# A first layer in fp32r triples, and a new order of the side jobs in two attention layers

## The chip, the cores and the metric

The kernel runs on one core of a Trainium2 chip. Its time is device microseconds of one execution, and lower is better. Matrix products run on TensorE (PE in the rows, its weight loads PEld), the rest on VectorE (DVE), ScalarE (ACT) and GpSimd (POOL); SyncE (SP) issues most of the transfers. PE writes only to the eight banks of PSUM, and the other engines carry results from there to SBUF.

## The reference

Six layers in a row work on a tensor of 4 images, 512 channels and 16 x 16 pixels. The change touches the first layer and both attention layers; the row recursion between them, two mixture-of-experts layers and a dense layer stay as they are.

```
# layer 0, per image, xf: 512 channels x 256 pixels
q = w1 @ xf + b1;  k = w2 @ xf + b2          # 64 rows each
v = w3 @ xf + b3                             # 512 rows
attn = softmax(q.T @ k, axis=-1)             # 256 x 256
x = alpha * (v @ attn.T) + x
# attention of layers 2 and 3, 4 images of 256 tokens, 16 heads of 32
xn = layernorm(t);  q, k, v = xn @ Wq, xn @ Wk, xn @ Wv
w = softmax(q @ k.T / sqrt(32))              # layer 3: causal
t = t + (w @ v) @ Wo + bo
```

## The kernel before

Everything is one program with a hand-written order per engine; semaphores tie the engines together, so what stands behind a waiting instruction on its engine waits too.

**The number format.** A plain fp32 product is one call, which shows as two records in the trace. Most of the kernel uses triples instead: an operand is split into a high part (ACT copies it to the type fp32r) and a low part (the full value less the high part, a subtraction on DVE or POOL), and `parted` gives three fp32r products, high x high, high x low and low x high, into one PSUM sum. Before the change the first layer alone uses plain fp32.

**First layer (L617 to L654 on PE).** Channels lie on the partitions, in four chunks of 128 (`XTK`, the input x). PE makes q and k for all 1024 pixels as two maps of 64 rows (L621: 4 chunks x 2 maps x 2 halves), then the values of eight blocks of 128 pixels (`product` at L609, 4 chunks each); after the second block come the scores of all images. DVE copies each block of values out (L1302) and takes the maxima, ACT takes the exponentials, DVE scales them (`p_0`), PE flips them (`flip`, L613), ACT copies the flipped ones out (L1035), and PE mixes them with the values, chunk by chunk (L609 again, 128 x 256). DVE adds the result to x (L1319, L1323). The row recursion (L667) begins when the first chunks are done.

**Attention (layers 2 and 3, same code, `attention`).** An image has eight units of work, each one row block of one group of heads. They are taken in pairs (u, u+1). For each pair PE flips the weights of unit u (L613), makes the scores of the next pair (`scores`, L736; in layer 3 a causal mask ahead of it, L730), flips unit u+1 and mixes both with the values (`mixes`, L768). DVE takes the maxima of the scores (`tops`, L1433), ACT the exponentials (`exps`, L1085), DVE scales them (`weights`, L1444), and ACT copies flipped weights out (L1094).

Between these stand side jobs, most of them for the next image b+1: the norm's rows are flipped (`rows_flip`) into columns, which ACT copies as the high part (`columns`, L1068; in layer 3 first scaled by four small instructions, L1064) and DVE as the low part (`columns_low`, L1413) into the one buffer `xnt`; then four `maps` make q and k (DVE carries q out, L1420, and ACT k, L1074), two `values` make v, and `project` is the output projection, whose sum DVE adds to the residual (L1455). All side jobs share PSUM bank 7, so each waits until the one ahead has been carried out. `job(b, n)` and `job_after(b, n)` set the order on PE, `rest(b, n)` on DVE: units 0 and 1 flip rows, units 2 to 5 make the maps, 6 and 7 the values; the second projection of the image before stands behind unit 1's flips, and the first of this image behind unit 5. `stats` and `norm` of image b+2 lie on DVE among them; in layer 3 `stats` first adds two gathered rows (L1373).

Of the kernel before, what the change touches and what calls it, by code (L numbers as in the profile page):

```python
# [34 lines left out]
P = 128  # L35
# [78 lines left out]
def build(nc, a):  # L114
    ctx = ExitStack()
    with ctx:
# [26 lines left out]
        gidx = sb("gidx", [P, 4], I32)  # L143
        stat = sb("stat", [P, 6])
# [32 lines left out]
        w1_0, w2_0 = chunks(WC[:, 0:KC * CR]), chunks(WC[:, KC * CR:2 * KC * CR])  # L177
        w3_0 = chunks(WC[:, 512:512 + KC * D])
# [6 lines left out]
        pt_0 = WAB[:, 8192:8192 + 2 * T].rearrange("p (b j i) -> p b j i", b=B, j=2)  # L185

        xnt = [chunks(XE[:, 1024 * m:1024 * m + 1024]) for m in range(2)]
# [82 lines left out]
        dve_own, pool_own, tick = sem("dve_own"), sem("pool_own"), sem("tick")  # L270
        l0_qk, l0_qk_out, l0_v, l0_v_out, l0_s, l0_nm, l0_e, l0_p, l0_t, l0_t_out, l0_o = (sem("l0_" + n) for n in (
# [90 lines left out]
        def _(sp):  # L362
            sp.dma_start(w1_0, a["w1"].rearrange("(k p) n -> p k n", p=P)).then_inc(ld_qk, 16)
            sp.dma_start(w2_0, a["w2"].rearrange("(k p) n -> p k n", p=P)).then_inc(ld_qk, 16)
# [3 lines left out]
            sp.dma_start(w3_0, a["w3"].rearrange("(k p) n -> p k n", p=P)).then_inc(ld_l0, 16)  # L368
            sp.dma_start(CST[:, :], a["const"]).then_inc(ld_const, 16)
            sp.dma_start(SMA[:, :], a["small"]).then_inc(ld_const, 16)  # L370
            sp.dma_start(wc_1, a["wc"].rearrange("(k p) n -> p k n", p=P)).then_inc(ld_l1, 16)
# [3 lines left out]
            sp.dma_start(OB[:, :], a["ob2"].partition_broadcast(P)).then_inc(ld_a2, 16)  # L375
            sp.dma_start(base_d, a["base_d"].rearrange("(k p) n -> p k n", p=P)).then_inc(ld_base, 16)
# [228 lines left out]
        def _(pe):  # L605
# [10 lines left out]
            pe.wait_ge(ld_qk, 32)  # L616
            for k in range(KC):  # L617
                pe.wait_ge(ld_x[k], 16)
                for m, w in enumerate((w1_0, w2_0)):
                    for n in range(2):  # L620
                        last = nc.tensor.matmul(PS[0:CR, 2 * m + n, :], w[:, k, :], XTK[:, k, 512 * n:512 * n + 512],  # L621
                                                start=k == 0, stop=k == KC - 1)
                        if k == KC - 1:
                            last.then_inc(l0_qk, 1)
            pe.wait_ge(ld_l0, 16)
            for n in range(NT):
# [8 lines left out]
                if n >= 4:  # L635
                    pe.wait_ge(l0_v_out, n - 3)
                product(PS[:, 4 + n % 4, :],
                        [(XTK[:, k, P * n:P * n + P], w3_0[:, k, :]) for k in range(KC)]).then_inc(l0_v, 1)

            pe.wait_ge(ld_const, 32)  # L640
# [9 lines left out]
            for c in range(KC):  # L650
                for b in range(B):
                    last = product(PS[:, 2 * c + b // 2, PIX * (b % 2):PIX * (b % 2) + PIX],
                                   [(R[:, 2 * b + j, P * c:P * c + P], pt_0[:, b, j, :]) for j in range(2)])
                last.then_inc(l0_o, 1)  # L654
# [29 lines left out]
            def parted(high, low):  # L684

                return [(high[0], high[1]), (high[0], low[1]), (low[0], high[1])]

            def attention(l):
# [16 lines left out]
                def maps(b, w, pair, bank):  # L705

                    for h in range(2):
                        g = 2 * pair + h
                        last = product(PS[:, bank, PIX * h:PIX * h + PIX], [one for k in range(KC) for one in parted(
                            (w(0, k, g), xnt[0][:, k, :]), (w(1, k, g), xnt[1][:, k, :]))])  # L710
                    last.then_inc(s["qk"], 1)

                def values(b, t, bank):
                    tok = slice(P * t, P * t + P)
                    product(PS[:, bank, :], [one for k in range(KC) for one in parted(
                        (xnt[0][:, k, tok], A["v"](0, k)), (xnt[1][:, k, tok], A["v"](1, k)))]).then_inc(s["v"], 1)
# [39 lines left out]
                def mixes(u):  # L756
# [3 lines left out]
                    if g == 0:  # L760
                        pe.wait_ge(s["cl"], HEAD + 2 * b + t)
                    for f in range(2):
# [16 lines left out]
                def job(b, n):  # L779

                    nxt = b + 1 < b0 + B
                    if n == 0 and nxt:
                        pe.wait_ge(s["ve"], HEAD + 2 * b + 2)
                        rows_flip(b + 1, 0, 7)
                    if n == 1 and nxt:
                        pe.wait_ge(s["xl"], HEAD + 2 * b + 3)
                        pe.wait_ge(s["res"], HEAD + 2 * b)
                        rows_flip(b + 1, 1, 7)
                    if n == 2 and nxt:
                        pe.wait_ge(s["xl"], HEAD + 2 * b + 4)  # L790
# [4 lines left out]
                    if n == 4 and nxt:  # L795
                        pe.wait_ge(s["qe"], HEAD + 2 * b + 4)
                        maps(b + 1, A["k"], 0, 7)
                    if n == 5 and nxt:
                        pe.wait_ge(s["ke"], HEAD + 2 * b + 3)
                        maps(b + 1, A["k"], 1, 7)  # L800
                    if n == 6 and nxt:
                        pe.wait_ge(s["res"], HEAD + 2 * b + 1)
                        values(b + 1, 0, 7)
                    if n == 7 and nxt:
                        pe.wait_ge(s["ve"], HEAD + 2 * b + 3)
                        values(b + 1, 1, 7)

                def job_after(b, n):

                    nxt = b + 1 < b0 + B  # L810
                    if n == 0 and b > b0:
# [1048 lines left out]
```

## Time and profile before

| what | value |
|---|---|
| time, median of 3 runs | 1932.68 us (1931.63 to 1936.42) |
| profiled execution, its time | 1937.91 us |
| its span in the trace | 1936.1 us |
| PE, PEld busy | 89%, 74% of the span |
| DVE, ACT, POOL busy | 51%, 39%, 18% |
| mean granted clock | 0.945 of full speed |

The profiled execution is 5.2 us above the median. The 1.8 us between its time and its span lie around the span. PE carries the chain of work that ended last for 76% of the span. First layer: 0 to 72.6 us; row recursion: to 186.5; attention of layer 2: to about 403; attention of layer 3: about 948 to 1182.

### The profile page before, as it was taken

How to read it: one execution, taken by the hardware profiler on the slowest of the kernel's cores; microseconds unless marked ns; L12 is line 12 of the kernel's file. 1: busy time of each engine (PE TensorE's matmuls, PEld its weight loads, DVE VectorE, ACT ScalarE, POOL GpSimd, SP SyncE). 2: the span in 40 equal slices, each digit the busy share in tenths (PEclk: the TensorE clock that was granted, in tenths of full speed). 3: DMA queues.
4: the chain of work that ended last, by engine and by line, in shares of the span. 5: the costliest groups of instructions: out<-in, count | busy, mean ns of one | idle time of the engine just before them, and what ended most of it. 6: DMA issues, size and time to landing. Idle time of an engine off the chain costs nothing.

```text
span 1936.1 us, 32495 instructions
## 1 busy us (share of the span) xinstructions
PE 1718.2 (89%) x9980; PEld 1432.5 (74%) x9981; DVE 996.1 (51%) x1841; ACT 752.5 (39%) x1587; POOL 349.5 (18%) x418
## 2 busy tenths in 40 slices
PE   8999799889989999999478884999899998999982
PEld 3898677668768888888366763888688787898871
DVE  2233666654644436455466565344553635455665
ACT  1230355633333324334235554444333224344451
POOL 0030200000301213132221105000000432334430
PEclk9999899999999999999689996999999999999995
DMA  6000000120054324454400021000500025355666
GB/s 242 0 0 0 1 1 2 66 76 1 1 196 153 129 110 152 162 208 161 174 1 1 1 110 65 1 0 1 222 1 1 1 55 171 135 177 178 209 205 228
DMA packets 75416, 174.14 MB, mean 90 GB/s; under 512 B 16288, under 2 KB 22592, under 8 KB 69696
## 3 DMA queue, kind: packets, MB, share of 16 engines
q1 hardware_dynamic: 64064, 141.45, 20.6%
q0 software_dynamic: 11264, 31.53, 4.8%
q8 instruction: 54, 0.88, 0.2%
q14 instruction: 34, 0.28, 0.1%
HBM read 150.87 MB, written 22.08 MB: 89 GB/s over the span
## 4 chain that ended last, share of the span: by engine, by line
PE 76%; DVE 12%; ACT 4%; DMA 3%; issue 3%; POOL 1%; DVEq 0%; SPq 0%; POOLq 0%; ACTq 0%
PE PS L609 25%; PE PS L952 17%; PE PS L972 9%; PE PS L914 9%; PE PS L667 6%; PE PS L613 5%; PE PS L736 2%; ACT SC L1085 2%; DVE mx L1433 2%; DVE R L1373 2%; PE PS L768 1%; DMA WC<-in_e_gu 1%; PE PS L621 1%; DVE SC L1524 1%; DVE WE L1719 1%
## 5 line engine op out<-in xcount | busy, mean ns | idle before, releaser
L952 PE MATMUL PS<-WE,XE 128*128 128x512 f32 (+1 forms) x1944 | 398.4, 362 | 8.4 <-DVE WE L1719 7.3
L952 PEld LDWEIGHTS PS<-WE,XE 128*128 128x128 f32 x1944 | 340.8, 190 | 49.9 <-issue 8.5
L609 PE MATMUL PS<-XH,GU 128*128 128x512 f32 x864 | 280.9, 394 | 12.8 <-DVE XL L1531 9.6
L613 PE MATMUL PS<-CST,SC 128*128 128x128 f32 (+2 forms) x1149 | 178.2, 293 | 90.1 <-DVE SC L1408 27.4
L613 PEld LDWEIGHTS PS<-CST,SC 128*128 128x128 f32 (+2 forms) x1149 | 143.0, 150 | 127.5 <-issue 40.4
L972 PE MATMUL PS<-WE,XE 128*128 128x512 f32 (+1 forms) x855 | 215.0, 403 | 12.6 <-DVE WE L1719 7.0
L1719 DVE TENSOR_TENSOR WE<-WC,WE 128x704 fp32r<-128x704 f32 (+2 forms) x144 | 191.7, 1371 | 64.6 <-ACT WE L1207 43.0
L914 PE MATMUL PS<-DN,HID 128*128 128x512 f32 x840 | 202.3, 390 | 3.4 <-DVE HID L1703 3.2
L609 PEld LDWEIGHTS PS<-XH,GU 128*128 128x128 f32 x864 | 164.5, 190 | 48.9 <-DVE XL L1531 9.9
L972 PEld LDWEIGHTS PS<-WE,XE 128*128 128x128 f32 (+1 forms) x855 | 158.4, 191 | 46.5 <-DVE WE L1719 7.7
L914 PEld LDWEIGHTS PS<-DN,HID 128*128 128x128 f32 x840 | 157.3, 188 | 37.4 <-DVE HID L1703 5.0
L609 PE MATMUL PS<-XL,GU 128*128 128x512 f32 x432 | 169.9, 393 | 0.0
L1085 ACT ACTIVATE SC<-PS,nm 128x256 f32<-128x256 f32 (+1 forms) x256 | 111.6, 461 | 63.3 <-DVE nm L1434 63.3
L1223 ACT ACTIVATE SC<-PS 128x512 f32<-128x512 f32 (+1 forms) x81 | 40.9, 531 | 221.4 <-PE PS L952 220.0
L1740 DVE TENSOR_TENSOR SC<-PS,SC 128x512 f32<-128x512 f32 (+1 forms) x81 | 47.4, 607 | 148.4 <-ACT SC L1223 147.0
L1207 ACT ACTIVATE WE<-WC 128x704 fp32r<-128x704 f32 (+1 forms) x96 | 106.8, 1161 | 41.5 <-PE PS L952 21.4
L609 PE MATMUL PS<-XE,WE 128*128 128x256 f32 x640 | 102.7, 296 | 13.1 <-DVE WAB L1420 6.9
L667 PE MATMUL PS<-XT,WC 128*128 x960 | 111.2, 276 | 2.1 <-DVE XT L1340 0.4
L667 PEld LDWEIGHTS PS<-XT,WC 128*128 128x128 f32 x960 | 109.6, 192 | 3.9 <-issue 3.6
L609 PEld LDWEIGHTS PS<-XE,WE 128*128 128x128 f32 x640 | 91.0, 200 | 21.1 <-DVE WAB L1420 8.4
L1703 DVE TENSOR_TENSOR HID<-SC,HID 128x512 fp32r<-128x512 f32 x70 | 48.5, 692 | 105.4 <-ACT HID L1194 105.3
L537 POOL DMA_INDIRECT slot_dst<-choice,H x48 | 53.4, 1112 | 245.7 <-DVE H L1624 231.7
(219 smaller groups left out, 2320.0 us busy)
## 6 DMA issues: line engine op xcount, KB each, us to landing
WC<-in_e_gu SPq DMA_DIRECT2D x16, 2048.0 KB, 8.4
WC<-in_e_gu SPq DMA_DIRECT2D x32, 704.0 KB, 4.3
WC<-in_e_d SPq DMA_DIRECT2D x16, 1024.0 KB, 7.3
WC<-in_e_d SPq DMA_DIRECT2D x16, 512.0 KB, 4.1
WAB<-ytok SPq DMA_DIRECT2D x8, 1024.0 KB, 12.5
WAB<-in_s_w SPq DMA_DIRECT2D x1, 5632.0 KB, 16.2
WAB<-in_base_gu SPq DMA_DIRECT2D x4, 1024.0 KB, 6.0
xrows<-SC SPq DMA_DIRECT2D x16, 256.0 KB, 2.5
```

Source lines behind the costliest of these rows:

```text
L537: nc.gpsimd.indirect_dma_start(out=slot_dst[l], out_offset=bass.IndirectOffsetOnAxis(ap=posi[:, t, j:j + 1], axis=0), in_=choice[:, j, t:t ...
L609: last = nc.tensor.matmul(out, lhsT, rhs, start=n == 0, stop=n == len(pairs) - 1)
L613: return nc.tensor.transpose(out, src, ident if ident_ is None else ident_)
L667: mm = nc.tensor.matmul(PS[:, o, 0:B * WW], wc_1[:, k, P * o:P * o + P], XT5[:, k, :, bass.ds(h, 1), :], start=k == 0, stop=k == KC - 1, s ...
L914: last = nc.tensor.matmul(PS[:, 4 + i, :], lhsT, rhs, start=f == 0 and n == 0, stop=f == nf - 1 and n == 2)
L952: last = nc.tensor.matmul(PS[:, 2 * blk + part, 0:bw], lhsT, rhs, start=k == 0 and m == 0, stop=k == KC - 1 and m == 2)
L972: last = nc.tensor.matmul(PS[:, 7, :], lhsT, rhs, start=m == 0 and p == 0, stop=m == 1 and p == len(pairs) - 1)
L1085: last = nc.scalar.activation(PR[:, n % 2, h, 0:w], two_banks(n)[:, h, 0:w], ACT.Exp, bias=nm[:, c:c + 1], scale=SCALE, accum_out=sums[:, ...
L1207: nc.scalar.activation(e_gu[l][0][:, 2 * h + k, :], e_in[l][h][:, k, :], ACT.Copy).then_inc(s[f"hi{h}"], 1)
L1703: v.tensor_tensor(hid_l[c % 2], hid[:, c % 2, :], hid_h[c % 2].bitcast(F32), ALU.subtract).then_inc(s["hl"], 1)
L1719: v.tensor_tensor(dst, full, high.bitcast(F32), ALU.subtract).then_inc(s[name], 1)
L1740: v.tensor_tensor(h_e[:, blk, 0:bw], PS[:, 2 * blk + 1, 0:bw], sg_e[:, blk, 0:bw], ALU.mult).then_inc(s["hh"], 1)
```

## The change

1. First layer: w1 and w2 are loaded side by side, and one map of 128 rows makes q and k at once. All products but the scores become fp32r triples. ACT makes the high parts of w1/w2, x, w3, the values and the flipped weights, DVE the low parts. The load of `base_d` on SP moves behind the mixing, since its place now holds parts of the first layer; a small transfer of b2 to the upper partitions is added.
2. Attention: `xnt` becomes two buffers, by the image's parity. Rows of image b+2 are flipped in slots of image b; those of the second image are flipped ahead of the loop. Where units had `job` and `job_after`, each pair now has three slots: 0 behind the scores, 1 behind the second flips, 2 behind the mixes. Both projections move ahead of the other jobs of their pair.

The core of the diff:

```
-            for k in range(KC):
-                pe.wait_ge(ld_x[k], 16)
-                for m, w in enumerate((w1_0, w2_0)):
-                    for n in range(2):
-                        last = nc.tensor.matmul(PS[0:CR, 2 * m + n, :], w[:, k, :], XTK[:, k, 512 * n:512 * n + 512],
...
+            for k in range(KC):
+                pe.wait_ge(l0_xl, k + 1)
+                if k == 0:
+                    pe.wait_ge(l0_wl, 1)
+                for n in range(2):
+                    at = slice(512 * n, 512 * n + 512)
+                    for m, (lhsT, rhs) in enumerate(parted((w12[0][:, k, :], x[0][:, k, at]), (w12[1][:, k, :], x[1][:, k, at]))):
+                        last = nc.tensor.matmul(PS[:, n, :], lhsT, rhs, start=k == 0 and m == 0, stop=k == KC - 1 and m == 2)
...
+                def of_pair(b, pair, slot):
+
+                    nxt, next2 = b + 1 < b0 + B, b + 2 < b0 + B
+                    if (pair, slot) == (0, 0) and b > b0:
+                        pe.wait_ge(s["xl"], HEAD + min(2 * b + 4, 2 * (b0 + B)))
                         pe.wait_ge(s["ve"], HEAD + 2 * b + 2)
+                        project(b - 1, 1)
+                    if (pair, slot) == (0, 1) and nxt:
+                        pe.wait_ge(s["xl"], HEAD + 2 * b + 4)
+                        pe.wait_ge(s["ve"], HEAD + 2 * b + 2)
                         pe.wait_ge(s["res"], HEAD + 2 * b)
                         maps(b + 1, A["q"], 0, 7)
-                    if n == 3 and nxt:
+                    if (pair, slot) == (1, 0) and nxt:
                         pe.wait_ge(s["qe"], HEAD + 2 * b + 3)
                         maps(b + 1, A["q"], 1, 7)
...
+                    if (pair, slot) == (1, 1) and nxt:
                         pe.wait_ge(s["qe"], HEAD + 2 * b + 4)
                         maps(b + 1, A["k"], 0, 7)
...
+                    if (pair, slot) == (2, 0) and nxt:
...
+                    if (pair, slot) == (2, 1):
...
                         project(b, 0)
+                    if (pair, slot) == (2, 2) and next2:
+                        pe.wait_ge(s["res"], HEAD + 2 * b + 1)
+                        rows_flip(b + 2, 0, 7)
+                    if (pair, slot) == (3, 0) and nxt:
...
+                        values(b + 1, 0, 7)
+                    if (pair, slot) == (3, 1) and nxt:
+                        pe.wait_ge(s["ve"], HEAD + 2 * b + 3)
+                        values(b + 1, 1, 7)
+                    if (pair, slot) == (3, 2) and next2:
+                        pe.wait_ge(s["ve"], HEAD + 2 * b + 4)
+                        rows_flip(b + 2, 1, 7)
...
+                def rest(b, pair, slot):
+
+                    nxt, next2, last = b + 1 < b0 + B, b + 2 < b0 + B, b == b0 + B - 1
+                    if next2 and pair in (0, 1) and slot == 0:
+                        stats(b + 2, pair)
+                    if next2 and pair in (1, 2) and slot == 1:
+                        norm(b + 2, pair - 1)
+                    if (pair, slot) == (0, 0) and b > b0:
                         residual(b - 1, 1)
+                    if nxt and (pair, slot) == (0, 1):
+                        queries_out(b + 1, 0, 7)
```

ACT in the first layer, from its table load to the branch into the row recursion, before (H is `q_0`, `k_0` and `p_0`, WAB the flipped weights):

```order
L1026 ACT_TABLE_LOAD
L1026 ACTIVATE H<-PS,SMA 64x512 x4
L1030 ACTIVATE H,sums<-PS,nm 128x256 x8
L1035 ACTIVATE WAB<-PS 128x512 x4
L1037 UNCONDITIONAL_BRANCH
```

And the same stretch of the change, up to the last copy (WE and WCR hold the parts, SCR the values' high parts, b_high the moved b2):

```order
L1041 ACT_TABLE_LOAD
L1041 ACTIVATE WE<-WC 128x512
L1045 ACTIVATE WE<-XT 128x1024 x4
L1049 ACTIVATE WE<-WC 128x512 x4
L1053 ACTIVATE H<-PS,SMA 64x512
L1054 ACTIVATE H<-PS,b_high 64x512
L1053 ACTIVATE H<-PS,SMA 64x512
L1054 ACTIVATE H<-PS,b_high 64x512
L1060 ACTIVATE SCR<-PS 128x512 x3
L1065 ACTIVATE H,sums<-PS,nm 128x256 x8
L1060 ACTIVATE SCR<-PS 128x512 x5
L1071 ACTIVATE WCR<-PS 128x512 x4
```

Nine copies now stand ahead of the q and k that ACT carries out, and the eight values that DVE copied pass through ACT, five of them behind the exponentials.

PE at the start of layer 2's attention, from the first values ahead of the loop, before (L736 are scores, L613 flips):

```order
L609 MATMUL PS<-WE,XE 128x512 x12
L736 MATMUL PS<-XT,WAB 128x256 x8
L609 MATMUL PS<-WE,XE 128x512 x12
L613 MATMUL PS<-CST,SC 128x128 x8
L736 MATMUL PS<-XT,WAB 128x256 x8
L613 MATMUL PS<-CST,SC 128x128 x16
```

And of the change, up to the first map of q for the second image (L618, WCR is the second buffer of `xnt`):

```order
L618 MATMUL PS<-WE,XE 128x512 x12
L752 MATMUL PS<-XT,WAB 128x256 x8
L618 MATMUL PS<-WE,XE 128x512 x12
L622 MATMUL PS<-CST,SC 128x128 x16
L752 MATMUL PS<-XT,WAB 128x256 x8
L622 MATMUL PS<-CST,SC 128x128 x8
L618 MATMUL PS<-WCR,WE 128x256 x24
```

The eight row flips of the second image stand ahead of the first scores of the loop, and the map follows the first pair's second flips; before, a mix, another unit's flips and scores came first.

DVE where the second image of layer 2 begins, before, from the low part of the context (L1413 is the columns' low part, L1455 the residual):

```order
L1449 TENSOR_TENSOR ctxT_low<-PS,SCR 128x512
L1433 TENSOR_REDUCE mx<-PS 128x2x2
L1434 TENSOR_SCALAR nm<-mx 128x2x2
L1433 TENSOR_REDUCE mx<-PS 128x2x2
L1434 TENSOR_SCALAR nm<-mx 128x2x2
L1413 TENSOR_TENSOR XE<-PS,XE 128x4x128
L1455 TENSOR_TENSOR R<-PS,R 128x512
```

And of the change, from the same instruction (L1456 and L1457 are `stats`, L1516 the residual):

```order
L1510 TENSOR_TENSOR ctxT_low<-PS,SCR 128x512
L1501 RECIPROCAL rinv<-sums 128x2x2
L1505 TENSOR_SCALAR SC<-SC,rinv 128x256 x4
L1494 TENSOR_REDUCE mx<-PS 128x2x2
L1495 TENSOR_SCALAR nm<-mx 128x2x2
L1494 TENSOR_REDUCE mx<-PS 128x2x2
L1495 TENSOR_SCALAR nm<-mx 128x2x2
L1456 BN_STATS stat<-R 128x6
L1457 BN_AGGR mv<-stat 128x2
L1516 TENSOR_TENSOR R<-PS,R 128x512
```

The columns are gone from here; the weights stand behind the context now, and `stats` of two images on stands ahead of the residual.

## Rows read from the trace of the kernel before

**Rows 1.** Windows by stage: length, busy time per engine, granted clock, DMA.
```profile
186.50:233.58 47.08, 36.26 (x272) 31.28 (x272) 26.21 (x54) 16.80 (x50) 8.43 (x12) 0.86 0.00 1
233.58:280.84 47.26, 42.97 (x412) 35.54 (x409) 31.02 (x76) 27.26 (x88) 4.12 (x6) 0.96 0.01 1
...
327.92:362.23 34.31, 33.93 (x336) 28.95 (x333) 21.49 (x53) 20.35 (x66) 0.00 (x0) 1.00 0.09 29
...
948.00:1004.99 56.99, 32.65 (x225) 26.53 (x225) 32.88 (x66) 18.95 (x63) 15.80 (x32) 0.71 0.14 53
1004.99:1056.28 51.29, 42.80 (x380) 35.13 (x376) 32.12 (x80) 26.74 (x96) 8.12 (x16) 0.93 0.00 1
```

**Rows 2.** Timeline of PE, first layer: start us, us, line, shape, records.
```profile
6.53 16.86 PE L621 MATMUL PS<-XT,WC 128*64 128x512 f32 x32 [6.53 <-DMA XT<-in_x]
...
23.32 7.13 PE L609 MATMUL PS<-WC,XT 128*128 128x512 f32 x16
...
30.38 3.72 PE L609 MATMUL PS<-H 64*128 64x256 f32 x16
...
34.03 20.87 PE L609 MATMUL PS<-WC,XT 128*128 128x512 f32 x48
...
55.77 1.94 PE L613 MATMUL PS<-CST,H 128*128 128x128 f32 x16 [0.88 <-DVE R L1302]
...
58.56 14.08 PE L609 MATMUL PS<-WAB,R 128*128 128x256 f32 x64 [0.84 <-ACT WAB L1035]
```

**Rows 3.** Line 366, which loads x: issues, then time to landing.
```profile
L366 SPq DMA_DIRECT2D XT<-in_x x4: 499/507/507, 1.8 to 3.4; - x4
...
DMA to landing us min/median/max: 4.6/5.9/7.1
```

**Rows 4.** Groups by line and shape: busy us, mean ns, idle before.
```profile
L1045 ACT ACTIVATE WE<-WAB 128x1024 fp32r<-128x1024 f32 x8 | 7.7, 1042 | 0.0
...
L1392 DVE TENSOR_TENSOR WCR<-WC,WE 128x1024 fp32r<-128x1024 f32 x4 | 4.6, 1220 | 0.0
...
L1302 DVE COPY R<-PS 128x512 f32<-128x512 f32 x8 | 5.5, 692 | 26.8 <-PE PS L609 26.8
...
L1035 ACT ACTIVATE WAB<-PS 128x512 f32<-128x512 f32 x4 | 2.1, 602 | 16.0 <-PE PS L613 16.0
...
L1433 DVE TENSOR_REDUCE mx<-PS 128x4 f32<-128x1024 f32 x16 | 19.5, 1222 | 1.7 <-PE PS L736 1.7
```

**Rows 5.** Chain of waits: start us, us, what.
```profile
238.30 3.13 PE PS L609 x24
...
252.90 3.00 PE PS L609 x12
...
271.18 4.62 PE PS L609 x12
275.80 0.83 issue
...
427.40 2.72 PE PS L914 x12
```

**Rows 6.** Timeline of PE, attention of layer 2: start us, us, wait ahead.
```profile
222.80 1.07 PE L613 MATMUL PS<-CST,SC 128*128 128x128 f32 x8 [2.62 <-DVE WAB L1426]
...
271.18 0.73 PE L609 MATMUL PS<-WE,SCR 128*128 128x512 f32 x2 [1.98 <-DVE XE L1413]
```

**Rows 7.** Timeline of PE and DVE, attention of layer 3.
```profile
990.19 1.09 PE L613 MATMUL PS<-CST,SC 128*128 128x128 f32 x4 [5.32 <-DVE WAB L1428]
...
1007.76 1.53 DVE L1373 SCALAR_TENSOR_TENSOR R<-WAB,wk,R 128x512 f32<-128x512 f32 x2
...
1011.21 0.50 PE L609 MATMUL PS<-XE,WE 128*128 128x256 f32 x2 [2.32 <-DVE WAB L1420]
...
1045.27 0.51 PE L609 MATMUL PS<-WE,SCR 128*128 128x512 f32 x1 [2.55 <-DVE XE L1413]
...
1054.67 0.61 PE L730 MATMUL PS<-causalb,identb 128*128 128x256 bf16 x4 [2.49 <-ACT SC L1085]
```

More of the change, by code:

```diff
@@ L184, in build @@
         p_0 = chunks(H[:, 2 * T:4 * T], NT)
-        pt_0 = WAB[:, 8192:8192 + 2 * T].rearrange("p (b j i) -> p b j i", b=B, j=2)
-        xnt = [chunks(XE[:, 1024 * m:1024 * m + 1024]) for m in range(2)]
+        pt_p = [part.rearrange("p (b j i) -> p b j i", b=B, j=2) for part in (WCR[:, 4608:6656], WE[:, 8192:10240])]
+        xnt = {l: [[chunks(part[:, 1024 * m:1024 * m + 1024]) for m in range(2)] for part in (XE[:, 0:2048], other)]
+               for l, other in ((2, WCR[:, 1024:3072]), (3, WE[:, 2 * HALF - 3072:2 * HALF - 1024]))}
         kT = [chunks(XT[:, 2048 + 1024 * u:3072 + 1024 * u]) for u in range(2)]
@@ L613, in flip, with parted @@
                 return nc.tensor.transpose(out, src, ident if ident_ is None else ident_)
[L616 removed]
+            def parted(high, low):
+                return [(high[0], high[1]), (high[0], low[1]), (low[0], high[1])]
+            w12, w3, x = ([chunks(part) for part in parts] for parts in (w12_p, w3_p, x_p))
             for k in range(KC):
[L618 to L625 removed]
+                pe.wait_ge(l0_xl, k + 1)
[5 more added lines that the diff above has]
+                        last = nc.tensor.matmul(PS[:, n, :], lhsT, rhs, start=k == 0 and m == 0, stop=k == KC - 1 and m == 2)
+                    if k == KC - 1:
+                        last.then_inc(l0_qk, 1)
             for n in range(NT):
@@ L636, in _ @@
                     pe.wait_ge(l0_v_out, n - 3)
-                product(PS[:, 4 + n % 4, :],
-                        [(XTK[:, k, P * n:P * n + P], w3_0[:, k, :]) for k in range(KC)]).then_inc(l0_v, 1)
-            pe.wait_ge(ld_const, 32)
+                tok = slice(P * n, P * n + P)
+                for k in range(KC):
+                    if n == 0:
+                        pe.wait_ge(l0_wl, k + 2)
+                    for m, (lhsT, rhs) in enumerate(parted((x[0][:, k, tok], w3[0][:, k, :]), (x[1][:, k, tok], w3[1][:, k, :]))):
+                        last = nc.tensor.matmul(PS[:, 4 + n % 4, :], lhsT, rhs, start=k == 0 and m == 0, stop=k == KC - 1 and m == 2)
+                last.then_inc(l0_v, 1)
+            pe.wait_ge(ld_const, 48)
             pe.wait_ge(l0_p, 1)
@@ L651, in _ @@
                 for b in range(B):
-                    last = product(PS[:, 2 * c + b // 2, PIX * (b % 2):PIX * (b % 2) + PIX],
-                                   [(R[:, 2 * b + j, P * c:P * c + P], pt_0[:, b, j, :]) for j in range(2)])
+                    last = product(PS[:, 2 * c + b // 2, PIX * (b % 2):PIX * (b % 2) + PIX], [one for j in range(2) for one in parted(
+                        *((v_p[m][:, 2 * b + j, P * c:P * c + P], pt_p[m][:, b, j, :]) for m in range(2)))])
                 last.then_inc(l0_o, 1)
@@ L1290, in _, with less @@
             v = nc.vector
-            dve.wait_ge(ld_const, 32)
+            def less(dst, full, high):
+                return v.tensor_tensor(dst, full, high.bitcast(F32), ALU.subtract)
+            dve.wait_ge(l0_wh, 1)
+            less(w12_p[1], w12_0, w12_p[0]).then_inc(l0_wl, 1)
+            for k in range(KC):
+                at = slice(T * k, T * k + T)
+                dve.wait_ge(l0_xh, k + 1)
+                less(x_p[1][:, at], XT[:, at], x_p[0][:, at]).then_inc(l0_xl, 1)
+            for k in range(KC):
+                at = slice(D * k, D * k + D)
+                dve.wait_ge(l0_wh, k + 2)
+                less(w3_p[1][:, at], w3_0[:, at], w3_p[0][:, at]).then_inc(l0_wl, 1)
+            dve.wait_ge(ld_const, 48)
             dve.wait_ge(made, 2)
@@ L1312, in _ @@
             v.tensor_tensor(p_0, p_0, rinv[:, 0:NT].unsqueeze(2).to_broadcast([P, NT, PIX]), ALU.mult).then_inc(l0_p, 1)
-            values_out(5, NT)
+            values_low(3, NT)
+            for b in range(B):
+                dve.wait_ge(l0_th, b + 1)
+                less(pt_p[1][:, b, :, :].rearrange("p j i -> p (j i)"), PS[:, 4 + b, :],
+                     pt_p[0][:, b, :, :].rearrange("p j i -> p (j i)")).then_inc(l0_t_out, 1)
             for c in range(KC):
```

174 lines of the change are left out of this document (90 added, 84 removed).

## Prediction, before the change was run

> **What bounds the kernel now.** I read the page first: PE is busy 89% of the span and carries three quarters of the chain, so PE's own work and PE's waits set the time. Then I cut the span into stages [rows 1]. The reader is to see three kinds of stage there. In the last window of layer 2 with maps and without row flips (327.92 to 362.23) PE is busy 33.93 of 34.31 us at full clock: there only fewer products help. In an image with row flips (233.58 to 280.84) it is busy 42.97 of 47.26 us at a granted clock of 0.96, so some 4.3 us are waits and about 2 are lost to the clock; layer 3's image (1004.99 to 1056.28) leaves 8.5 us idle and has 0.93. At the start of each attention PE is idle for 11 us of 47 and for 24 of 57.
>
> Third came PE's timeline in the first layer [rows 2]. Its groups stand nearly end to end, so PE's products are the layer's length: 72.6 us. Fourth, the timelines of the waits in attention [rows 6, 7]: PE waits 1.98 us in layer 2 and 2.55 us in layer 3 for the low part of the columns, with a projection queued behind that wait, and in layer 3 another 2.49 us for exponentials, since ACT made the columns ahead of them. Last, the chain [rows 5] says what such a wait costs beyond itself: a projection of 12 products takes 3.00 us where PE came from work, and 4.62 us right behind the 1.98 us wait. Its products then run at 1.2 instead of 2.4 GHz for part of the way.
>
> **The first layer, step by step.** A plain fp32 product of 128 x 512 is two records of 0.435 us (48 in 20.87) [rows 2], 0.87 us. An fp32r product of this shape takes 0.227 us (12 in 2.72) [rows 5], a triple 0.68. So a triple costs 0.78 of the plain product, and joining q and k halves their number.
>
> - Start. The first chunk of x lands at 1.8 + 4.6 = 6.4 us, the last at 3.4 + 7.1 = 10.5 [rows 3]. Each must now be copied on ACT (1.04 us) and subtracted on DVE (1.22) [rows 4] before PE may use it, so PE begins at 8.7 instead of 6.5. The later chunks come 1.2 us apart, faster than PE needs them.
> - q and k: 24 products x 0.227 = 5.4 us. Before, 32 records took 16.86 where 32 x 0.435 = 13.9 would do: the first 6 us ran at half rate, which cost 3 us. I keep these 3: done at 8.7 + 8.4 = 17.1.
> - The four chunks of w3 are split meanwhile: ACT is through with x at 11.6, and needs 4 x 0.6, DVE 4 x 0.7. That is hidden as long as w3, the transfer behind x, lands by about 13.7; each later us is one us of waiting at the first values.
> - Values: 32 triples, 21.8 us, for 28.0 (7.13 + 20.87). Scores stay 3.7.
> - Behind the last values stood 0.88 us for a copy; now a copy of 0.6 and a subtraction of 0.7 follow each other: 1.5. The flips stay 1.9. Behind them stood 0.84 us; the last subtraction comes on top, and DVE's four follow in a queue: 2.1. These two are PE idle, so the price with cover gone is all of it. Five of the eight values pass ACT only behind the exponentials, and DVE scales in between; PE has five values (13.6 us) queued in that time, which covers it.
> - Mixing: 96 products of 128 x 256 at about 0.125 us (24 in 3.13 or somewhat less) [rows 5] are 12.0 us, for 14.08 [rows 2].
>
> The sum is 17.1 + 21.8 + 3.7 + 1.5 + 1.9 + 2.1 + 12.0 = 60.1 us against 72.6: **12.5 us less**. The ends: 14 if the half-rate start shrinks and the mixes reach 0.12; 9 if they begin at half rate behind the two idle stretches (1.5 more) and w3 is 2 us late. The row recursion behind it, the added small transfer and the later load of `base_d` cost nothing: the recursion is a chain of its own, and `base_d` is first read some 340 us later, with nothing but that stage's loads behind it on SP.
>
> **Attention of layer 2.** No product goes away; only waits can. I played the four in-order queues through with the rows' durations.
>
> - Start. PE idles 2.62 us before the loop's first flips [rows 6]. The next image's row flips, 1.1 us, move into that gap and are free. Two column copies (0.6 each) now stand on ACT ahead of the second unit's exponentials, so the next scores come some 1.4 us later. Then, with no projection to do in the first pair, the first map follows at once, about 228 instead of 233.6. What the old order had done by then (a mix, flips, scores) follows behind it, so the second q map begins near 235 instead of 238.3 [rows 5]: 3 us.
> - At the turn of an image. Gone are the 1.98 us wait, its 1.6 us of half clock and the 0.83 us behind the projection: 4.4 us. The projection now needs context, high and low part only, about 1.4 us behind the last mixes, while PE has row flips, flips and scores to do (2.6 us). But on DVE the order behind the context is: weights (1.3), two maxima (2 x 1.22 and their scaling, 2.8), `stats` of two images on (0.9), and then the residual (0.7 at 128 x 512, like the copy) [rows 4]. Bank 7 is free only then. By my count PE stands 1.9 us there before the first q map, where `stats` is done, and 1.0 where it is not; 0.6 more at the first k map, whose bank waits for q behind `stats`; 0.8 at the projection of slot 1, which waits for ACT to carry k out; 0.3 at the second values. That is about 3.1 to 3.6 us given back per image.
> - So 47.2 us become about 46 in two images, 1.2 us each, if half of the new waits also halve the clock. With the start: **5.5 us**. Both ends: 2 if all new waits are followed by half clock, 9 if the waits fill up with work.
>
> **Attention of layer 3.** The same, with dearer pieces: columns take five instructions on ACT, about 2.1 us, `stats` adds two gathered rows (1.53 more) [rows 7].
>
> - Start. PE idles 5.32 us before the first flips [rows 7]. The row flips fall into it. But both column copies share one buffer, so ACT does one, waits for DVE, does the other, and only then makes the second exponentials: the scores of the loop wait about 4 us, near 995. The first q map starts near 998 instead of 1004.99; 2.7 us of the old order's work is still to do then. Gain 4 us.
> - At the turn: gone are 2.55 + 0.83 + 2.49 us and some 1.3 of half clock, 7.2. New are about 1.9 at the projection (ACT's columns stand ahead of the context's copy), 2.6 at the first q map where residual waits behind the gathered `stats`, 2.8 at the first k map for the same reason (2.32 of this existed before, at the second q map [rows 7]), and 0.7 each at k and at the values. Without half clock an image shrinks from 51.3 to 49.5; with it behind the three long waits it is no shorter. I take 0.5 us for each of two images.
>
> Together **5 us**, between -1 and 10. The last image of each layer has no side jobs but projections, and its end is a chain through maxima and exponentials: no change.
>
> **The sum.** 12.5 + 5.5 + 5 = 23 us off the profiled execution's 1937.9 gives 1914.9. That execution stands 5.2 us above the median of the runs, so the median should go from 1932.7 to **about 1910**. Of the forecast, more than half rests on the first layer, whose prices are rows of the trace; the attention part is a small difference of larger sums.
>
> **The rule of the skill that speaks against it.** The row: after 1.98 us without a matmul, in a stretch of flips, mixes and scores, the next projection takes 4.62 us instead of 3.00 [rows 5, 6]. The Trainium skill, "TensorE: Matmul & The Clock Gate", Part 1, has it that half clock is the default and only sustained activity lifts it, so that a gap brings the array back to it. By that rule every wait I moved could cost its 1.3 to 1.6 us again; the trace so far agrees for the waits named. That makes the first rival.
>
> **The rivals.**
>
> 1. *The waits move and the clock follows.* About eight new waits of 2 to 3 us (three at q maps, four at k maps, the rest at projections) halve the clock after each: 8 x 1.3 = 10 us, and attention gives nothing. For it speak [rows 5, 7], against it that some of the new waits stand behind a projection or a map, where PE had been busy at full rate. Time: 1932.7 - 12.5 = 1920.
> 2. *Attention gives more.* The count above may be too strict on DVE, which is busy only 31 of 47 us [rows 1]. If the new waits shrink to half, layer 2 gives 9 and layer 3 10 us: 1932.7 - 31.5 = 1901.
> 3. *Slower.* Bank 7 becomes one serial chain at the start of each image: context, projection, residual, q map, q out, next map. It decides from the point where the six image starts lose 29 us more than I count (the 23 and the 6 that can be told), nearly 5 us each. If both the residual and the carrying out of q waited behind a second gathered `stats`, 2.5 us each, that is 6 x 5 = 30 more and 1940. Against it: PE has 7 us of flips, mixes and scores between these jobs.
> 4. *The first layer doesn't pay.* If splitting on ACT and DVE were late throughout, 1.2 us for each of eight values, the layer would give 3 us instead of 12.5, and the whole 1919. Against it: DVE is idle for most of the layer.
>
> **Chances and range.** A measurement of this kernel can hardly tell less than 0.3%, 5.8 us, from no change. The forecast, 1904 to 1916, has 0.58; rival 1 has 0.18 and rival 4 0.05, both about 1916 to 1924; rival 2 has 0.13, 1895 to 1904; rival 3 has 0.03, and 0.03 is left for no change that can be measured. 1900 to 1921 leaves out half of rival 2, a part of rivals 1 and 4, and the rest above: 2 in 10. Faster 0.93, same 0.04, slower 0.03.
>
> **What would show it.** First layer: PE's first product near 8.7, last mix near 60; values at 0.227 us a product; 1.5 and 2 us idle around the flips. Attention: no wait for the columns' low part ahead of a projection; the first q map near 5 us earlier from the layer's start; new waits of PE for the residual (first q map) and for q carried out (first k map), larger in layer 3. I am wrong if the first layer ends later than 64 us, if the period of an image in layer 2 stays at 47 us or falls under 44, or if the clock in layer 3's images falls below 0.93.

## The result and the profile after

The changed kernel takes **1899.2 us** (median of 4 runs, 1898.0 to 1900.6) against 1933.6 for the kernel before (4 runs, 1931.6 to 1936.4): a ratio of 0.982, interval 0.981 to 0.983, 34 us less. The forecast was 1910, with a range of 1900 to 1921, so the time lies just below the range. The direction and the first layer came as forecast; attention gave more than twice what the forecast had for it.

The profiled execution of the changed kernel spans 1896.1 us; its granted clock is 0.952 (0.945 before). First its windows by stage, in the columns of [rows 1]: the first layer, layer 2's start, two images of layer 2 from first q map to first q map, layer 3's start and two of its images.

```profile
0.00:59.81 59.81, 47.23 (x248) 39.94 (x250) 26.10 (x38) 22.65 (x46) 3.14 (x12) 1.00 0.45 161
...
172.07:211.07 39.00, 30.82 (x216) 27.18 (x217) 22.53 (x43) 11.14 (x31) 8.45 (x12) 0.87 0.00 1
211.07:255.77 44.70, 41.51 (x410) 34.65 (x409) 32.28 (x80) 29.86 (x99) 4.83 (x8) 0.99 0.01 1
255.77:300.20 44.43, 42.12 (x415) 35.32 (x416) 30.06 (x75) 26.91 (x89) 3.74 (x5) 1.00 0.01 1
918.00:968.08 50.08, 27.30 (x184) 23.30 (x185) 29.90 (x53) 14.83 (x43) 15.84 (x32) 0.70 0.18 65
968.08:1017.10 49.02, 40.14 (x379) 33.37 (x377) 34.18 (x90) 29.93 (x114) 7.81 (x18) 0.99 0.00 1
1017.10:1066.33 49.23, 42.57 (x376) 35.80 (x377) 28.54 (x77) 25.05 (x89) 6.81 (x15) 0.93 0.00 1
```

Against [rows 1]: an image of layer 2 went from 47.26 to 44.70 us and its clock from 0.96 to 0.99; one of layer 3 from 51.29 to 49.02 and 49.23, its clock from 0.93 to 0.99 and 0.93.

The chain of the changed kernel in the first layer (start us, length, engine, line, records; L637 is the q-k map, L656 the values, L622 the flips, L618 scores and mixes) answers to [rows 2]:

```profile
9.18 7.83 PE PS L637 x24
17.01 5.55 PE PS L656 x24
22.56 3.65 PE PS L618 x16
26.21 16.86 PE PS L656 x72
...
44.56 0.65 PE PS L622 x4
...
48.40 11.58 PE PS L618 x96
```

The recursion's first product starts at 59.8 us instead of 72.5. In attention, PE's waits from the first q map of layer 2's third image to the next one (first list: what PE waited for, us in total, times, longest) and in two images of layer 3 (second list):

```profile
PE PS L618 <- DVE R L1516: 2.3, 2, 1.6
PE PS L618 <- ACT XT L1110: 0.7, 1, 0.7
PE PS L618 <- DVE WAB L1481: 0.6, 1, 0.6
PE PS L618 <- DVE WAB L1487: 0.2, 1, 0.2
PE PS L618 <- DVE ctxT_low L1510: 0.2, 1, 0.2
```

```profile
PE PS L618 <- DVE WAB L1481: 5.3, 2, 2.7
PE PS L618 <- DVE ctxT_low L1510: 4.3, 2, 2.1
PE PS L618 <- DVE H L1516: 2.7, 2, 2.3
PE PS L618 <- DVE XE L1474: 1.0, 1, 1.0
PE PS L618 <- DVE WE L1474: 1.0, 1, 1.0
PE PS L618 <- ACT XT L1110: 0.8, 2, 0.4
PE PS L622 <- DVE SC L1505: 0.4, 1, 0.4
```

L1516 is the residual (in layer 2 it writes R, in layer 3 H), L1481 the carrying out of q, L1110 that of k, L1510 the context's low part, L1474 the columns' low part. (In both lists the waits for the residual are those at two turns: 1.6 and 0.7 in layer 2, 2.3 and 0.4 in layer 3.) The wait of [rows 6, 7] for the columns ahead of a projection is gone; the new waits that the forecast named are there.

For the stages I take marks that stand at the same place in both orders: DVE's first `stats` of a layer, the end of each image's last mixes, and the start of the layer's last residual. The table has two kernels for each part of the code, since the first two experiments below each keep one half of the change. Microseconds:

| stretch | old code | new code | forecast |
|---|---|---|---|
| start to layer 2's first stats | 192.7, 189.3 | 176.6, 176.8 | -12.5 |
| layer 2, first stats to the end of image 1 | 72.9, 72.8 | 71.0, 71.0 | -3 |
| layer 2, image 2 | 47.2, 46.9 | 44.5, 44.5 | -1.2 |
| layer 2, image 3 | 46.5, 45.0 | 42.4, 42.3 | -1.2 |
| layer 2, image 4, to the last residual | 38.7, 37.9 | 35.0, 35.0 | 0 |
| layer 3, first stats to the end of image 1 | 89.9, 90.3 | 86.7, 86.8 | -4 |
| layer 3, image 2 | 51.3, 51.2 | 51.0, 51.0 | -0.5 |
| layer 3, image 3 | 47.8, 48.0 | 42.5, 42.5 | -0.5 |
| layer 3, image 4, to the last residual | 38.3, 38.4 | 33.9, 34.0 | 0 |

The first line needs a word. Up to the last mix, the same old code took 72.5 us in the execution of before and 70.7 in the second, since its start ran longer or shorter at half rate; the new code took 59.8 and 60.1. From there to the token flips it was 114.0 us in both old ones and 112.3 in both new ones, which the last experiment takes up; and the token flips took 5.4 us in the one execution of before and 3.7 in all others. So 12.6 us of the first line stand in either comparison, 1.7 of them in the recursion, and up to 3.5 more are that execution's. The layers give 11.2 and 13.4 (means of both columns): 37 us, against 34 (32 to 37) by the runs.

### The profile page after: what moved, and what is told of

It is laid out like the page before. It is cut to its first block, busy times and chain, and to the rows that moved or that the text cites. A ratio compares the mean times of both kernels' runs of the same rounds, so it can differ in the third digit from the quotient of the medians.

```text
span 1896.1 us, 32638 instructions
## 1 busy us (share of the span) xinstructions
PE 1685.9 (89%) x10036; PEld 1429.8 (75%) x10037; DVE 1001.3 (53%) x1854; ACT 762.7 (40%) x1604; POOL 348.3 (18%) x418
## 4 chain that ended last, share of the span: by engine, by line
PE 74%; DVE 15%; ACT 4%; DMA 3%; issue 2%; POOL 1%; SPq 0%; DVEq 0%; POOLq 0%; ACTq 0%
PE PS L618 23%; PE PS L970 18%; PE PS L990 10%; PE PS L932 9%; PE PS L686 6%; PE PS L622 4%; DVE mx L1494 2%; DVE R L1432 2%; DVE SC L1505 1%; ACT SC L1121 1%; PE PS L656 1%; PE PS L786 1%; DVE SC L1589 1%; PE PS L752 1%; DVE XL L1596 1%
## 5 line engine op out<-in xcount | busy, mean ns | idle before, releaser
L618 PE MATMUL PS<-XH,GU 128*128 128x512 f32 x864 | 280.3, 393 | 15.5 <-DVE XL L1596 9.6
L622 PE MATMUL PS<-CST,SC 128*128 128x128 f32 (+2 forms) x1149 | 174.2, 289 | 80.9 <-DVE SC L1468 26.7
L622 PEld LDWEIGHTS PS<-CST,SC 128*128 128x128 f32 (+2 forms) x1149 | 140.2, 147 | 114.9 <-issue 32.3
L618 PEld LDWEIGHTS PS<-XH,GU 128*128 128x128 f32 x864 | 163.7, 190 | 51.4 <-DVE XL L1596 9.9
L618 PE MATMUL PS<-XL,GU 128*128 128x512 f32 x432 | 169.5, 392 | 0.0
L618 PEld LDWEIGHTS PS<-XL,GU 128*128 128x128 f32 x432 | 82.0, 190 | 16.8
L1817 DVE COPY SC<-PS 128x512 f32<-128x512 f32 x60 | 41.4, 689 | 100.5 <-PE PS L990 100.5
```

The source lines that it names most:

```text
L618: last = nc.tensor.matmul(out, lhsT, rhs, start=n == 0, stop=n == len(pairs) - 1)
L622: return nc.tensor.transpose(out, src, ident if ident_ is None else ident_)
```

## The experiments

**The two halves apart.** One kernel has the new first layer and the old attention.

> The first layer as changed (one q-k map, triples, base_d loaded late), attention as before. Theory (the two parts are independent): the first layer ends near 59.8 us and the images of attention keep their 47.2 and 51.3 us; time 1918 to 1921, 13 to 16 us under the kernel before, the upper figure if the row recursion keeps its 114 us, the lower if it shrinks to 112.3 as in the changed kernel. Rival (the first layer gave most of the 34 us by some later effect): under 1912.

1925.9 us against 1935.0, ratio 0.995 (0.993 to 0.997): 9 us less, between 6 and 13. That is less than the 13 to 16 expected; in its profile, the first stats stand at 176.8 as in the changed kernel, and attention keeps its old lengths (table, second figures of the old code). Its five runs lie between 1920.6 and 1927.2, the profiled one at 1922.9; why the median shows less than the stages do, no trace tells. The other kernel has the old first layer and the new attention.

> Attention as changed, the first layer as before. Theory: from the medians 34.4 less 13 to 16 remain, so 1912 to 1915; the stages of the two profiled executions add up to 25.7 us for attention, which would give 1908. Image of layer 2 near 44.6 us, of layer 3 near 49.1. Rival (the parts need each other, or the forecast's 10.5 us for attention was right and the rest is a difference between executions): 1923. The row recursion stays at 114 us if it was the first layer that changed it.

1911.9 us, ratio 0.988 (0.986 to 0.990): 23 us less. The halves add up to 32 of the 34 us, and their stages are those of the table. So neither half needs the other, and the attention half is the larger. Inside that half, the second buffer, the earlier row flips and the three slots were not run apart; the next experiment moves one projection alone.

**The first projection of the last image.** The forecast had "no change" for the last image of a layer. The edit:

```
-                    if (pair, slot) == (2, 1):
+                    if (pair, slot) == (2, 1 if nxt else 2):
```

> The changed kernel, but in the last image of each attention layer the first projection stands behind the mixes again instead of ahead of them. Theory (the last images gained because that projection fills a wait of PE): PE waits 2.2 us again ahead of the mixes and the projection runs at half clock, so about 3 us more for each of two layers, 1905. Rival (the last images gained by the order on ACT and DVE alone): within 1 us of 1899.

1904.2 us, 5 more than the changed kernel. The last image grew from 35.0 to 36.2 us in layer 2 and from 33.9 to 39.2 in layer 3. The kernel before in layer 3, at the mixes of the third pair (in the last bracket the wait ahead of them):

```profile
1162.70 0.42 PE L768 MATMUL PS<-SC,WAB 128*32 128x128 f32 x2 [2.69 <-ACT WAB L1094]
```

This kernel there, the mixes in the timeline and the projection behind them in the chain:

```profile
1122.72 0.43 PE L786 MATMUL PS<-SC,WAB 128*32 128x128 f32 x2 [3.04 <-ACT WAB L1130]
```

```profile
1124.65 4.83 PE PS L618 x12
```

and the same place in the changed kernel:

```profile
1123.84 0.30 PE L786 MATMUL PS<-SC,WAB 128*32 128x128 f32 x2 [0.25 <-ACT WAB L1130]
```

With the projection ahead of the mixes PE waits 0.25 us there; with it behind them, 3.04, and the projection then takes 4.83 us instead of some 3. For layer 3 this is more than the whole gain (old code 38.3). In layer 2 it is 1.2 of 2.9 to 3.7 us; there the projection took 3.0 us behind the same 3.04 us wait, and 4.6 in both kernels with the old code. With these 1.6 us the moved projection would account for 2.8 there. What decides between 3.0 and 4.6 was not tried.

**DVE's order at the turn of an image.** The edit puts the residual and the second carrying out of q ahead of `stats` and `norm`:

```
+                    if (pair, slot) == (0, 0) and b > b0:
+                        residual(b - 1, 1)
+                    if nxt and (pair, slot) == (1, 0):
+                        queries_out(b + 1, 1, 7)
                     if next2 and pair in (0, 1) and slot == 0:
                         stats(b + 2, pair)
...
-                    if (pair, slot) == (0, 0) and b > b0:
-                        residual(b - 1, 1)
...
-                    if nxt and (pair, slot) == (1, 0):
-                        queries_out(b + 1, 1, 7)
```

> The changed kernel, with DVE doing the residual and the carrying out of q ahead of stats instead of behind them. Theory (PE's new waits at the first q map and the first k map are DVE's order, and cost what they last plus the half clock where it follows): layer 2 gains 0.9 and 2 x 0.6, layer 3 gains 2.2 + 1.5 and 2 x 2.6 + 1.5, together 12 at most; taking that a third of it comes back as other waits, 1899 to 1887, middle 1891. Rival (the waits only move, since stats then stand ahead of the weights of the next unit): 1897 or more.

1886.8 us, ratio to before 0.975 (0.973 to 0.978), 12 less than the changed kernel. Layer 2 is 2.6 us shorter and layer 3 8.4 (from first stats to last residual: 192.8 to 190.2, 214.1 to 205.7). The expected third did not come back. PE's waits in the two images of layer 3 (lines as above):

```profile
PE PS L618 <- DVE ctxT_low L1510: 4.3, 2, 2.1
PE PS L746 <- ACT SC L1121: 3.5, 1, 3.5
PE PS L618 <- DVE WAB L1481: 1.1, 2, 0.5
PE PS L618 <- DVE WE L1474: 1.0, 1, 1.0
PE PS L618 <- DVE XE L1474: 1.0, 1, 1.0
PE PS L618 <- DVE H L1516: 0.9, 2, 0.4
```

The 5.3 us for q became 1.1, and the 2.7 for the residual 0.9: most of those new waits was DVE's order. Image 2 of layer 3 went from 51.0 to 44.1 us: some 4 of waits, and 3.0 since the two maps that had run at half clock in it take 3.1 us again. (The 3.5 us stand ahead of the first image in both kernels.)

**A longer wait, and the clock.** In layer 2 both `stats` now go ahead of the residual:

```
                     if next2 and pair in (0, 1) and slot == 0:
-                        stats(b + 2, pair)
+                        if l == 3:
+                            stats(b + 2, pair)
+                        elif pair == 0:
+                            stats(b + 2, 0)
+                            stats(b + 2, 1)
```

> The changed kernel, but in layer 2 DVE does both stats of an image in the slot where it did the first, ahead of the residual. The wait at the first q map of the third image grows from 1.6 to 2.5 us, the one at the first k map (0.64) goes. Theory (a wait costs what it lasts; half clock follows only some): the stretch between the residuals on either side of that turn, 25.6 us, becomes 25.9 (0.9 more, 0.6 less), and the map behind the wait keeps 3.1 us. Rival (the clock falls behind every wait of this length, as the forecast's first rival had it): the map takes 4.6 us and the stretch 27.4.

PE's timeline at the first q map, in the changed kernel and in this one:

```profile
255.77 3.10 PE L618 MATMUL PS<-XE,WE 128*128 128x256 f32 x24 [1.60 <-DVE R L1516]
```

```profile
254.90 4.50 PE L618 MATMUL PS<-XE,WE 128*128 128x256 f32 x24 [2.53 <-DVE R L1516]
```

The wait came out as expected, 2.53 us, and the map behind it at half clock: the rival's case. Between the residuals on either side the stretch is 26.4 us (25.6 in the changed kernel): 1.4 for the clock less the 0.6 saved later. Neither figure of the expectation for it fits, since the added wait itself falls ahead of the first mark, where 18.9 us became 19.9; the two together are 1.8 longer, near 0.9 + 1.4 - 0.6. (1902.2 us in two runs, 3 above the changed kernel.)

**What joining and splitting gave in the first layer.** One kernel makes the joined map of plain fp32 products, the other makes two maps of triples.

```
-                    for m, (lhsT, rhs) in enumerate(parted((w12[0][:, k, :], x[0][:, k, at]), (w12[1][:, k, :], x[1][:, k, at]))):
-                        last = nc.tensor.matmul(PS[:, n, :], lhsT, rhs, start=k == 0 and m == 0, stop=k == KC - 1 and m == 2)
+                    last = nc.tensor.matmul(PS[:, n, :], chunks(w12_0)[:, k, :], XTK[:, k, at], start=k == 0, stop=k == KC - 1)
```

> The changed kernel, but the joined q-k map as plain fp32 products on x and w1, w2 as loaded; values and mixes stay triples. Theory (joining gave most of what q and k gained, triples little; the map no longer waits for the split): PE starts at 6.5 us, 8 products of 0.87 us and 3 us of half rate end at 16.5, against 16.9; the values wait for the split no longer than before; the first layer ends within 1 us of 59.8 and the time is within 2 us of the changed kernel. Rival (the triples matter here too, or the split comes late for the values without the map ahead of it): the first layer ends after 62.

1898.4 us (1896.9 to 1899.0), the same as the changed kernel within 1 us. Its chain (L636 the joined map, 8 products in 16 records):

```profile
6.54 9.48 PE PS L636 x16
...
47.41 13.11 PE PS L618 x96
```

The map starts 2.6 us earlier and ends at 16.0 instead of 17.0. The layer ends at 60.4, since the mixes behind the same 1.90 us of idle PE now take 13.1 us instead of 11.6. So for q and k triples give nothing on balance; joining does, as the next kernel shows. The two maps:

```
-                for n in range(2):
-                    at = slice(512 * n, 512 * n + 512)
+                for i in range(4):
+                    at, of = slice(512 * (i % 2), 512 * (i % 2) + 512), slice(CR * (i // 2), CR * (i // 2) + CR)
```

> The changed kernel, but q and k as two maps of 64 columns in triples, as the two plain maps were. Theory (a product costs by its 512 rows streamed, not by its 64 or 128 columns): 24 more products of 0.227 us, the first layer ends 5.5 us later, at 65.3. Rival (narrow products are cheaper, or the start hides them): under 62.

```profile
8.60 12.66 PE PS L637 x48
```

The layer ends at 64.0 us, 4.2 later: 5.6 for the 24 products, less 0.6 for an earlier start and 0.8 for a shorter spell at half rate (12.66 is 48 x 0.234 and 1.4; 7.83 is 24 x 0.234 and 2.2). And the time is 1904.2 us in two runs, 5 more. So a product with 64 outputs took as long as one with 128, 0.234 us for the 512 columns that it streams.

**Layer 3's columns behind the context.** On top of stats last:

```
+                    if next2 and n == 7 and l == 3:
+                        context_high(b, 1)
                     if next2 and n in (5, 7):
...
+                        if l == 3 and nxt:
+                            pe.wait_ge(s["col"], HEAD + min(2 * (b - b0) + 4, 2 * B))
```

(and the same order for the context's low part on DVE, the same semaphore ahead of the first values).

> The kernel with stats last, and in layer 3 two more things: at the turn of an image ACT and DVE take the context ahead of the second column copy, and PE waits only for ACT to have read bank 7, not for the columns' low part, ahead of that projection and of the first values. Theory (these are waits of 2.1 and 1.0 us that stand on PE's path twice): the wait at the projection falls to 0.5, at the values to 0, so 2 x 2.6 = 5 us less than with stats last, 1882. Rival (the column copies then come late for the next exponentials, or for the following q map): no gain, 1887 or more.

1883.3 us, ratio to before 0.974 (0.971 to 0.976), the fastest here. The interval overlaps that of stats last; layer 3 tells them apart: 201.2 us instead of 205.7, 4.5 less. Its longest waits in layer 3's images:

```profile
PE PS L746 <- ACT SC L1126: 3.5, 1, 3.5
PE PS L618 <- DVE H L1523: 2.4, 2, 1.2
PE PS L618 <- DVE WAB L1496: 1.3, 2, 0.6
```

The 4.3 us for the context's low part are gone; 1.5 of them stand at the residual now (L1523, 2.4 instead of 0.9).

**The recursion's 1.8 us.** Its code is the same in all kernels. In each of the 15 backward rows DVE pauses 0.16 and 0.27 us ahead of its third and fourth instruction with the old first layer, and with the new one 0.16 us ahead of the fourth alone (the first row of each differs a little). One row each from the timelines of the kernel before and of the changed one ("issue" is a pause with nothing to wait for):

```profile
138.25 0.63 DVE L1340 SCALAR_TENSOR_TENSOR XT<-PS,neg_lb,H 128x64 f32 x2 [2.26 <-PE PS L667]
139.04 0.28 DVE L1340 SCALAR_TENSOR_TENSOR XT<-PS,neg_lb,H 128x64 f32 x1 [0.16 <-issue]
139.60 0.28 DVE L1340 SCALAR_TENSOR_TENSOR XT<-PS,neg_lb,H 128x64 f32 x1 [0.27 <-issue]
```

```profile
125.37 0.96 DVE L1399 SCALAR_TENSOR_TENSOR XT<-PS,neg_lb,H 128x64 f32 x3 [2.37 <-PE PS L686]
126.49 0.28 DVE L1399 SCALAR_TENSOR_TENSOR XT<-PS,neg_lb,H 128x64 f32 x1 [0.16 <-issue]
```

Two kernels add tiny instructions to DVE far ahead of the loop, 12 in the kernel before and 4 in the changed one:

```
+            for _ in range(13):
                 own(v.tensor_scalar(neg_lb[:, :], small("lb", 0, KC), -1.0, None, ALU.mult))
```

> The kernel before, with 12 more tiny instructions of DVE (0.2 us each) at an idle time of the first layer, which set a value again that is there already. What is open: from the first layer's last mix to the token flips PE takes 114.0 us in both kernels with the old first layer and 112.3 in all with the new one, though the recursion's code is the same; in each of the 15 backward rows DVE pauses 0.27 us ahead of its fourth instruction with the old layer and not with the new. Theory (the pause hangs on where the loop's instructions lie in DVE's program, which the first layer's added instructions moved): the pause is gone or changes, and the stretch is 112.3 or another length than 114.0. Rival (it hangs on something the first layer leaves behind, or on the load of base_d): 114.0 again. Time 1931 to 1936.

> The changed kernel, with 4 more tiny instructions of DVE at an idle time of the first layer. Theory (as in the kernel before with 12 more): the backward rows may get another pause, and the stretch another length than 112.3, 114 if the pause comes back. Rival: 112.3 again. Time 1898 to 1902 either way.

The kernel before then takes 112.2 us from the last mix to the token flips instead of 114.0, and its rows are those of the new one:

```profile
136.57 0.96 DVE L1341 SCALAR_TENSOR_TENSOR XT<-PS,neg_lb,H 128x64 f32 x3 [2.37 <-PE PS L667]
137.69 0.28 DVE L1341 SCALAR_TENSOR_TENSOR XT<-PS,neg_lb,H 128x64 f32 x1 [0.16 <-issue]
```

The changed kernel gets a second pause of 0.16 us in each row and takes 112.0. From the first to the last, the 15 rows took 56.3 us in the kernel before, 54.1 in the changed one and in the kernel before with 12 more, and 54.3 in the changed one with 4 more. So the 1.8 us don't come from what the first layer computes or loads: 12 unrelated instructions ahead of the loop are enough. That the loop's place in DVE's program decides is the reading that is left; what about the place does it, no run shows. By the runs this is too little to see: 1934.6 against 1936.2, ratio 0.999 (0.998 to 1.001); the changed kernel with 4 more took 1896.9 in two runs.

## Why the prediction was right and wrong

- **First layer, -12.5: right in sum and in most terms.** End forecast at 60.1, measured 59.8. The old one ended at 72.5, and at 70.7 in the second execution, so against that one the layer gave 10.9; what differs between the two is how long the start ran at half rate. (By the runs of this half alone it is 9 us, 6 to 13, the recursion's 1.8 included.) The start was 9.2 instead of 8.7, the q-k map done at 17.0 (17.1), the values 22.4 us (21.8) since a product takes 0.234 us and not 0.227, scores 3.7, the idle stretches 1.50 and 1.90 (1.5 and 2.1), mixes 11.6 (12.0). The forecast's end at 9 had the mixes slow down behind the idle stretches; that was seen only with the plain map.
- **The recursion costs nothing: not quite.** It gave 1.8 us, by pauses in DVE's loop that no row of before could tell.
- **Starts, -3 and -4: right in mechanism, a little too large.** To the end of the first image they gave 1.9 and 3.4. The first q map of layer 2 stands 39.0 us behind the start of the token flips instead of 47.0, of which 1.6 are the token flips themselves; most of this lead is the old order's work that still follows, as forecast. By the end of the image the third image's rows are flipped too, about 1 us that the third image saves later.
- **Turns of layer 2, -1.2 each: the term for what goes was too small.** The first gave 2.6, the second 3.4. At the first the new waits were counted right: 1.60 (forecast 1.9), 0.64 (0.6), 0.69 (0.8), 0.16 (0.3) and 0.15 more, 3.2 in all. But gone were not 4.4 us. In the image of [rows 6] PE also had these waits, which the count left in (columns as in the lists of waits above):

```profile
PE PS L609 <- DVE WAB L1420: 0.7, 1, 0.7
PE PS L736 <- ACT SC L1085: 0.5, 1, 0.5
PE PS L609 <- ACT XT L1074: 0.3, 1, 0.3
```

  They stood ahead of the second q map, the scores and the second k map, and bring what is gone to 5.9. The difference is 2.7, the measured 2.6. (Image 3, at 42.4 us, lies under the 44 that the forecast named as a sign of being wrong.) No half clock followed (0.96 to 0.99). The forecast's own sum slips here: 4.4 less its four new waits, 3.6, is 0.8 before any half clock, so 1.2 with half clock behind half of them doesn't follow from its terms.
- **Turns of layer 3, -0.5 each: right for the first, wrong for the second.** The first gave 0.2 to 0.3: 2.14 us at the projection (1.9), 2.25 at the first q map (2.6), 2.67 at the first k map (2.8), 0.40 at k (0.7), 1.01 at the values (0.7), with half clock behind two of the three long waits. (The 1.8 us that it had without half clock don't come out of its terms: 7.2 and the 2.3 that existed, less 8.7, are 0.8.) The second gave 5.4. The wait at its first q map, which had been 2.25:

```profile
1066.33 0.48 PE L618 MATMUL PS<-WE 128*128 128x256 f32 x2 [0.44 <-DVE H L1516]
```

  At its first k map it is 0.53. No `stats` of an image two on stand there any more; with `stats` last, the first turn has the same 0.44 and 0.53, and its image takes 44.1 us. The third image's rows, about 1 us, had been flipped before. The forecast knew that `stats` end there ("1.0 where it is not", for layer 2) and priced both turns alike.
- **"The last image of each layer: no change" failed.** This is the step that was furthest off: a term put at nothing, and it gave 3.3 and 4.4 us. The forecast looked at this image's side jobs and not at where the first projection stands: ahead of the mixes of the third pair now, in a wait that PE had anyway. Moved back, it cost 1.2 and 5.3 us. The last images and the second turn of layer 3 are 12.6 of the 14 us that attention gave beyond the forecast; the turns of layer 2 are 3.5, and the starts gave 1.7 less than forecast.
- **The rivals.** The time is near that of the second rival, 1901, but that is luck: its mechanism, new waits half as long, did not come where `stats` still stand. The first rival had the clock follow every moved wait, and 1920; the clock followed some. In the changed kernel's layer 3 the chain has, for maps of 24 records,

```profile
981.01 3.13 PE PS L618 x24
...
1017.10 4.59 PE PS L618 x24
...
1030.51 4.64 PE PS L618 x24
```

  3.13 us is a map at the full 2.4 GHz, and it stands right behind a 2.66 us wait; 4.59 and 4.64 stand behind 2.25 and 2.67. Two of the five waits over 2 us between the first q maps of images 1 and 3 were followed by half clock, and the 1.60 at layer 2's turn was not. By the Trainium skill, "TensorE: Matmul & The Clock Gate", Part 1, half clock is the array's default and an idle array falls back to it; these rows agree for two of the waits and not for the other three. That PE had waited more ahead of the second and the third than ahead of the first does not settle it: in the last section the first one's wait, with no more waiting ahead of it, is followed by half clock. What decides stays open.

## What to carry to other kernels

When waits are moved, list every wait of the old period first, the half microseconds too, and price each image by the work that it really has; the last round of a loop, with fewer jobs, is a round of its own. A job that is ready early belongs ahead of a wait, not behind it: the same projection cost 3 us in one place and, with the wait, 8 in another in layer 3. And a new wait can be only the order of an in-order queue: moving two instructions ahead of a longer one gave back 12 us here, without a product less.

## What the runs showed of the hardware

The same wait is not always followed by the same clock. The 2.66 us wait ahead of layer 3's first k map was followed by a map of 3.1 us in six kernels. In the kernel with both stats early, whose layer 3 is the same code, the map took 5.49:

```profile
982.32 5.49 PE PS L618 x24
```

There the projection behind a 2.15 us wait took 4.57 instead of 3.02, and the next first q map, behind 0.70 us, 3.09 instead of 4.59. Layer 3, from first stats to last residual, took 215.9 us there and 214.1 to 214.9 in the others whose layer 3 is the same.

A loop's speed can change with instructions that are not in it: 12 instructions of DVE added far ahead of it made 15 rows 2.3 us shorter in sum (56.3 to 54.1), and the whole recursion 1.8 (114.0 to 112.2).
